# Moving a mask load, the first query projection and three VectorE steps in a four-stage transformer kernel

## The chip, the cores and the metric

The kernel runs on one NeuronCore of one Trainium2 chip. The metric is the device time of one execution in microseconds (us). Each core has TensorE (PE in the profile, its weight loads PEld), VectorE (DVE), ScalarE (ACT), GpSimd (POOL) and SyncE (SP), which here issues every DMA. Each engine runs its own list of instructions in order and waits on semaphores.

## The reference, cut to what matters

The program computes four residual updates of x (16 batches x 256 tokens x 256 features), with a context of 16 x 256 x 512:

```python
x = x + tanh(g_xattn[0]) * depool(layernorm(x), ctx, ...)         # stage A
x = x + tanh(g_ffn[0])   * coupled_mlp(layernorm(x), ...)         # stage B, 3 cycles
x = x + tanh(g_xattn[1]) * cross_attention(ctx, layernorm(x), mask)   # stage C
x = x + tanh(g_ffn[1])   * lowrank_ffn(layernorm(x))              # stage D
```

The change touches stage C and its start. There, for each of the 16 batches:

```python
src_trans = (src @ W_src.T + b_src) * src_mask[:, :, None]     # key half and value half
tgt_trans = (tgt @ W_tgt.T + b_tgt) * tgt_mask[:, :, None]     # query
scores = q @ k.T / sqrt(32)  (8 heads);  masked with -inf;  softmax
x_out = concat([tgt, attn @ v]) @ W_out.T + b_out
```

## The kernel before, in words

**Stage B** works on pairs of 512-token groups in slots 0 to 12 (`slot_b(p)`, PAIRS = 12, NG = 8 groups). Each slot runs the four layers of a small network on PE and ACT and `update_b(p-1, u)` on DVE for the two groups u of the pair before. When a group has had its three cycles, PE transposes it back (`back_b(n)`) and DVE adds it to x (`x_b(n)`).

**Stage C** has one body per batch b on each engine (`body_c(b)`), which pipelines three batches. To multiply float32 operands, each is split into a high part (fp32r) and a low part (the rest). For batch b the steps are:

- PE transposes the context (`ctxT_c`) and the normed x (`xnT_c`); ACT copies the high parts; DVE subtracts for the low parts (`ctxL_c`, line 2005, and `xnL_c`, line 2012).
- PE computes keys (`k_c`), values (`v_c`) and queries (`q_c`), all through `in_parts` (line 1444). `k_c(b)` needs both `ctxL_c(b)`; `q_c(b)` needs `xnL_c(b)`.
- DVE adds the bias and multiplies by the mask (`biased`, line 1998): `(bank + bias) * mask_b[b % 2]` for keys and for queries. It waits for the mask of its batch, `c_mask_in`.
- POOL splits the result into high and low parts (`split_k`, lines 741 and 743; `split_q`, lines 749 and 751).
- SP copies the parts head by head into `c_stack` (`stack_c`, line 555, 12 DMAs of 128 KB) and the row of mask penalties (`masks_c`, line 563, the last piece), after which PE may run `scores_c(b, 0)` (line 1493).
- DVE takes the maxima (`maxima_c`, line 2031), ACT the exponentials with their sums (`sums_c`, line 1006), and two rows with the shift go through `rows_c` (PE 1503, ACT 1022, SP 570) back into `c_stack`. PE computes the transposed scores (`scoresT_c`, line 1516), ACT the probabilities, PE `update_c` and `out_c`.

In the body of batch b, the mask of batch b+2 is used for the first time by the keys of batch b+2, at the end of DVE's body:

```python
                shift_c(b, 1)
                ...
                if ahead:
                    biased(c_kT, bank[4], bk_col, b + 2, c_k_ps, c_k_ok, c_k_split, 2 * (b + 2))
                    xnL_c(b + 2)
```

DVE's next body begins with `updateL_c(b, 0)` (line 2017), which PE's `rows_c(b, 1)` waits for, and `maxima_c(b+1, 0)`.

SP's list of one batch is written out by hand: `mask_in(b+2)` (line 529, 128 KB, one mask row for all partitions), `rows_c(b-1, 1)`, eight DMAs of `stack_c(b+1)`, `rows_c(b, 0)`, four more, `masks_c(b+1)`, `stream_c(b+3)` (line 538, 512 KB of context). `stack_c(b+1)` waits until `scoresT_c(b-1, 1, 1)` has read the buffer. `mask_in(b)` waits only for queries and keys of batch b-2, which have that buffer.

**Between B and C**, PE runs slot 11, `k_c(0)`, `q_c(0)`, slot 12 (layer 3, `back_b(4)`, `back_b(5)`, layer 4), `v_c(0)`, `ctxT_c(1)`, `back_b(6)`, `k_c(1)`, `xnT_c(1)`, then the first body. `back_b(4)` waits until DVE has finished both `biased` of batch 0, since it uses a bank of theirs.

Of the kernel before, what the change touches and what calls it, by code (L numbers as in the profile page):

```python
# [27 lines left out]
B, S, D, DC = 16, 256, 256, 512  # L28
# [7 lines left out]
NG = B * S // GROUP  # L36
# [82 lines left out]
def need(eng, sem, count):  # L119

    if isinstance(count, int) and count <= 0:
        return
    eng.wait_ge(sem, count)
# [49 lines left out]
def build(nc, x, ctx_in, lens, mask, g_xattn, g_ffn, w_in, b_in, g_res, g_init,  # L173
# [7 lines left out]
    with ExitStack() as whole:  # L181
        def sb(name, shape, dt=F32, stack=whole):
            return stack.enter_context(nc.sbuf_tensor(name, shape, dt))

        def sem(name):
            return whole.enter_context(nc.semaphore(name))

        banks = whole.enter_context(nc.psum_tensor("bank", [P, 8, 512], F32))
        bank = [banks[:, i, :] for i in range(8)]
# [27 lines left out]
        bk_col = sb("bk_col", [P, DK])  # L217
        bq_col = sb("bq_col", [P, DK])
# [97 lines left out]
        with ExitStack() as st:  # L316
# [26 lines left out]
            c_kT = sb("c_kT", [P, DK, S], F32, st)  # L343
            c_qT = sb("c_qT", [P, DK, S], F32, st)
# [4 lines left out]
        with ExitStack() as st:  # L349
# [53 lines left out]
        c_k_ps, c_k_ok, c_q_ps, c_q_ok, c_v_ps, c_vraw, c_v_ok = (sem("c_" + n) for n in (  # L403
            "kT_in_psum", "kT_ready", "qT_in_psum", "qT_ready", "v_in_psum", "v_biased", "v_ready"))
        c_k_split, c_qhi_ok, c_qlo_ok, c_stack_in = (sem("c_" + n) for n in (
            "k_parts_ready", "q_high_ready", "q_low_ready", "stacks_in"))
# [22 lines left out]
        def row_on_all(v):  # L429
            return v.partition_broadcast(P)  # L430
# [59 lines left out]
        def _(sp):  # L490
# [35 lines left out]
            def mask_in(b):  # L526
                need(sp, c_q_ok, b - 1)
                need(sp, c_k_ok, b - 1)
                sp.dma_start(mask_b[b % 2][:], row_on_all(mask[b])).then_inc(c_mask_in[b % 2], 16)
# [30 lines left out]
            def masks_c(b, s):  # L560
                if b < 2:
                    sp.wait_ge(s_ones, 16 * (b + 1))
                sp.dma_start(
                    c_stack[s][MASK_ROW:MASK_ROW + 1, 1, :, :, :].rearrange("p j g t -> p (j g) t").bitcast(F32),
                    neg_row[b:b + 1, :].unsqueeze(1).to_broadcast([1, QH * DK, S])).then_inc(c_stack_in, 16)
# [12 lines left out]
            masks_c(0, 0)  # L578
            stream_c(2, 0)
            for b in range(B):  # L580
                if b + 2 < B:
                    mask_in(b + 2)
                if b > 0:
                    rows_c(b - 1, 1 - b % 2, 1)
                if b + 1 < B:
                    stack_c(b + 1, 1 - b % 2, (0, 1))
                rows_c(b, b % 2, 0)
                if b + 1 < B:
                    stack_c(b + 1, 1 - b % 2, (2,))
                    masks_c(b + 1, 1 - b % 2)  # L590
                if b + 3 < B:
                    stream_c(b + 3, 1 - b % 2)
            rows_c(B - 1, 1, 1)
# [19 lines left out]
        def _(pool):  # L613
# [124 lines left out]
            def split_k(b):  # L738
                need_alone(pool, c_k_ok, b + 1, s_passed)
                need_alone(pool, c_stack_in, 16 * STACK_DMAS * b, s_passed)  # L740
                nc.gpsimd.tensor_copy(c_parts[:, K_HI, :, :], c_kT[:]).then_inc(c_k_split, 1)  # L741
                need(pool, c_k_split, 2 * b + 1)
                nc.gpsimd.tensor_tensor(c_parts[:, K_LO, :, :], c_kT[:], c_parts[:, K_HI, :, :].bitcast(F32),
                                        ALU.subtract).then_inc(c_k_split, 1)

            def split_q(b):
                need_alone(pool, c_q_ok, b + 1, s_passed)
                need_alone(pool, c_stack_in, 16 * STACK_DMAS * b, s_passed)
                nc.gpsimd.tensor_copy(c_parts[:, Q_HI, :, :], c_qT[:]).then_inc(c_qhi_ok, 1)
                need(pool, c_qhi_ok, b + 1)  # L750
                nc.gpsimd.tensor_tensor(c_parts[:, Q_LO, :, :], c_qT[:], c_parts[:, Q_HI, :, :].bitcast(F32),
                                        ALU.subtract).then_inc(c_qlo_ok, 1)
# [14 lines left out]
            def split_v1():  # L767
# [3 lines left out]
                pool.wait_ge(s_v1, 1)  # L771
                nc.gpsimd.tensor_tensor(v1_lo[:], v1_sb[:], v1_hi[:].bitcast(F32), ALU.subtract).then_inc(s_v1, 1)

            split_k(0)
            split_q(0)
            pool.wait_ge(s_scaled, 5)
            bias_c(0)
            split_k(1)
# [362 lines left out]
        def _(pe):  # L1141
# [306 lines left out]
            def k_c(b, s, dst=4, parts=range(DK)):  # L1448
                need(pe, c_ctxL_ok, 2 * b + 2)
                turned = [[c[s][:, f, :] for f in range(FK)] for c in (c_ctxT, c_ctxL)]  # L1450
                for m in parts:
                    weights = [[w[:, f, m * P:(m + 1) * P] for f in range(FK)] for w in wsrcT]
                    op = in_parts(bank[dst][:, m * S:(m + 1) * S], weights, turned)
                if DK - 1 in parts:
                    op.then_inc(c_k_ps, 1)
# [19 lines left out]
            def q_c(b, s, dst=5):  # L1475
                need(pe, c_xnL_ok, b + 1)
                for m in range(DK):
                    weights = [[w[:, c, m * P:(m + 1) * P] for c in range(DK)] for w in wtgtT]
                    op = in_parts(bank[dst][:, m * S:(m + 1) * S], weights,
                                  [[x[:, c, :] for c in range(DK)] for x in c_xnT[b % XNS]])  # L1480
                op.then_inc(c_q_ps, 1)
# [169 lines left out]
            slot_b(PAIRS - 1)  # L1651
            pe.wait_ge(s_wsplit, 2 * WT_BANKS)
            pe.wait_ge(c_ctxL_ok, 2)
            k_c(0, 0, 7)
            q_c(0, 0, 6)
            slot_b(PAIRS)
            v_c(0, 0, 0, 3)
            v_c(0, 0, 1, 3)
# [74 lines left out]
        def _(dve):  # L1733
# [89 lines left out]
            def rows(t, count):  # L1823
                return x_sb[:, t:t + count, :].rearrange("p k d -> p (k d)")
# [52 lines left out]
            def x_b(n):  # L1877
                dve.wait_ge(b_back, n + 1)
                for h in range(2):
                    xh = rows(GT * n + 2 * h, 2)  # L1880
                    op = v.scalar_tensor_tensor(xh, bank[back_banks(n)[h]][:], gates[:, 1:2], xh, ALU.mult, ALU.add)
                op.then_inc(b_x2, 1)
# [72 lines left out]
            def slot_b(p):  # L1955
                units = units_at(p)
                if p in (PAIR_ROUND - 1, PAIR_ROUND):
                    xn_b(group_of(p + 1, 0))
                    xn_b(group_of(p + 1, 1))
                if leaves(p - 2):  # L1960
                    x_b(group_of(p - 2, 0))
                    x_b(group_of(p - 2, 1))
                if units:
                    ahead_a(units[0])
                    finish_a(units[0])
                offset_b(p - 1)
                update_b(p - 1, 0)
                if p == PAIRS:
                    v_c(0, 3)
                    ctxL_c(1, 1, 1)  # L1970
                    ctxL_c(1, 1, 0)
                    update_b(p - 1, 1)
                    return
                if len(units) > 1:
                    ahead_a(units[1])
                update_b(p - 1, 1)
                if len(units) > 1:
                    finish_a(units[1])
                if leaves(p - 2):
                    stats_b(group_of(p - 2, 0))  # L1980
                    stats_b(group_of(p - 2, 1))
# [10 lines left out]
            def biased(dst, src_bank, col, b, ps, ok, used, use_count):  # L1992

                need(dve, c_mask_in[b % 2], 16 * (b // 2 + 1))
                need(dve, ps, b + 1)
                need(dve, used, use_count)
                for m in range(DK):
                    op = v.scalar_tensor_tensor(dst[:, m, :], src_bank[:, m * S:(m + 1) * S], col[:, m:m + 1],  # L1998
                                                mask_b[b % 2][:], ALU.add, ALU.mult)
                op.then_inc(ok, 1)  # L2000

            def ctxL_c(b, s, h, src=4):
                need(dve, c_ctxT_ok, 2 * b + 2 - h)
                need(dve, c_v_ps, b - 1)
                v.tensor_tensor(c_ctxL[s][:, 2 * h:2 * h + 2, :].rearrange("p c t -> p (c t)"), bank[src + h][:],
                                c_ctxT[s][:, 2 * h:2 * h + 2, :].rearrange("p c t -> p (c t)").bitcast(F32),
                                ALU.subtract).then_inc(c_ctxL_ok, 1)
# [146 lines left out]
            ctxL_c(0, 0, 0, 7)  # L2154
            slot_b(PAIRS - 1)
            xnL_c(0, 6)
            biased(c_kT, bank[7], bk_col, 0, c_k_ps, c_k_ok, c_k_split, 0)
            biased(c_qT, bank[6], bq_col, 0, c_q_ps, c_q_ok, c_qlo_ok, 0)
            slot_b(PAIRS)
            biased(c_kT, bank[4], bk_col, 1, c_k_ps, c_k_ok, c_k_split, 2)  # L2160
            xnL_c(1)
            x_b(NG - 2)
            over_batches(body_c)
            updateL_c(B - 1, 1, 1)
            xn_d(2)
# [53 lines left out]
```

## Time and profile before

| | |
|---|---|
| median of 3 runs | 692.38 us (692.32 to 695.85) |
| the profiled execution's own time | 692.38 us |
| its span, first to last instruction | 689.8 us |
| mean granted TensorE clock | 0.988 of full speed |
| PE / PEld busy | 640.4 us (93%) / 457.6 us (66%) |
| DVE / ACT / POOL busy | 476.5 (69%) / 444.9 (64%) / 217.4 us (32%) |
| stages A and B, about | 0 to 254 us |
| end of B and start of C | 254 to 281 us |
| stage C's batches | 281 to 600 us |
| stage D | 600 to 690 us |

A timeline row gives the start in us from the span's start, the length in us, the engine (SPq, PEq: its queue), the line, what is written from what, the number of instructions merged (x), and in brackets the idle time before it and who ended it. A merged row's length is that of the whole group.

### The profile page before, as it was taken

Reading aid. Unit: us, or ns where it says so; the run is one execution under the profiler, and the core shown is the slowest. Engines: PE = TensorE matmul, PEld = TensorE weight load, DVE = VectorE, ACT = ScalarE, POOL = GpSimd, SP = SyncE. Lnnn points to the kernel's source line nnn. Section 1 sums busy time; section 2 is a strip of 40 time slices with the busy share of each in tenths; the row PEclk is TensorE's granted clock in tenths of the full one; section 3 lists DMA queues with packets and bytes.
Section 4 is the critical chain, followed back from the end, with each engine's and each line's share of the span. In section 5 each row is a group of like instructions: output and inputs, shape, how many; then the busy total and the mean of one; then the engine's idle time right before and its main releaser. Section 6 shows DMA issues by size and latency. Waiting matters only on the chain.

```text
span 689.8 us, 12470 instructions
## 1 busy us (share of the span) xinstructions
PE 640.4 (93%) x4101; PEld 457.6 (66%) x4101; DVE 476.5 (69%) x1061; ACT 444.9 (64%) x1188; POOL 217.4 (32%) x313
## 2 busy tenths in 40 slices
PE   5988899999999998799999999999999986899997
PEld 3754555555544456788888888888788865555654
DVE  7973857776766859678888887787677886252522
ACT  7766655535545543777888878887787867445452
POOL 6574424210123303124444332333332220142110
PEclk9999999999999999799999999999999999899999
DMA  8831106501000005444444555345345440001112
GB/s 270 245 100 62 61 32 148 87 1 62 1 0 1 0 1 132 97 102 124 108 116 121 132 133 132 88 108 130 98 108 131 95 94 2 0 7 56 49 45 92
DMA packets 47986, 58.11 MB, mean 84 GB/s; under 512 B 13393, under 2 KB 26547, under 8 KB 47923
## 3 DMA queue, kind: packets, MB, share of 16 engines
q1 hardware_dynamic: 47922, 57.33, 31.6%
q8 instruction: 33, 0.54, 0.3%
q14 instruction: 31, 0.25, 0.1%
HBM read 27.46 MB, written 4.19 MB: 46 GB/s over the span
## 4 chain that ended last, share of the span: by engine, by line
PE 60%; SPq 15%; ACT 8%; DMA 6%; DVE 5%; issue 4%; POOL 3%; DVEq 0%; POOLq 0%; ACTq 0%
SPq L555 13%; PE bank L1224 12%; PE bank L1444 7%; PE bank L1236 6%; PE bank L1516 4%; PE bank L1685 4%; ACT c_junk L1006 4%; PE bank L1200 3%; PE bank L1675 3%; DMA c_stack<-c_rows 3%; PE bank L1204 2%; DMA c_stack<-neg_row 2%; PE bank L1493 2%; PE bank L1676 2%; PE bank L1533 2%
## 5 line engine op out<-in xcount | busy, mean ns | idle before, releaser
L1006 ACT ACTIVATE c_junk<-bank,c_nmx 128x256 bf16<-128x256 f32 x256 | 117.0, 475 | 11.3 <-DVE c_nmx L2031 11.3
L1224 PE MATMUL bank<-b_o,cw 128*128 128x512 f32 x192 | 90.6, 603 | 1.8 <-ACT b_o L865 1.8
L2031 DVE TENSOR_REDUCE c_nmx<-bank 128x4 f32<-128x1024 f32 x64 | 76.3, 1215 | 3.0 <-PE bank L1493 2.7
L841 ACT ACTIVATE b_h<-bank,cb 128x512 f32<-128x512 f32 x48 | 32.8, 686 | 51.0 <-PE bank L1224 51.0
L1123 ACT ACTIVATE d_h<-bank,b_col 128x512 f32<-128x512 f32 x64 | 39.6, 686 | 39.4 <-PE bank L1676 39.3
L1028 ACT ACTIVATE c_pT<-bank 128x1024 f32<-128x1024 f32 x64 | 61.5, 1013 | 5.0 <-PE bank L1516 4.9
L1224 PEld LDWEIGHTS bank<-b_o,cw 128*128 128x128 f32 x192 | 34.3, 190 | 43.4 <-issue 39.6
L1516 PE MATMUL bank<-c_stack 99*128 99x256 f32 x256 | 46.0, 310 | 11.7 <-DMA c_stack<-c_rows 8.5
L1006 ACT ACTIVATION_READ_ACCUMULATOR c_junk<-bank,c_nmx 128x1 f32 x256 | 53.2, 208 | 0.0
L644 POOL TENSOR_SCALAR n_tmp<-n_mv 128x2 f32<-128x2 f32 x16 | 3.7, 231 | 151.0 <-DVE n_mv L1771 151.0
L1516 PEld LDWEIGHTS bank<-c_stack 99*128 99x128 f32 x256 | 35.4, 197 | 21.2 <-DMA c_stack<-c_rows 14.3
L1493 PEld LDWEIGHTS bank<-c_stack 97*128 97x128 f32 x256 | 32.4, 189 | 17.2 <-DMA c_stack<-neg_row 6.9
L1236 PE MATMUL bank<-b_h,cw 128*128 128x512 f32 x96 | 43.7, 594 | 0.0
L1493 PE MATMUL bank<-c_stack 97*128 97x256 f32 x256 | 39.0, 295 | 4.7 <-DMA c_stack<-neg_row 4.7
L1200 PE MATMUL bank<-winT,a_xsT 128*128 128x256 f32 x128 | 35.2, 400 | 2.8 <-ACT a_xsT L820 1.7
L1868 DVE TENSOR_SCALAR b_tt<-b_tt,k_tt,b_kb 128x256 f32<-128x256 f32 x48 | 20.3, 465 | 25.1 <-ACT b_tt L857 25.1
L2037 DVE TENSOR_TENSOR c_fix<-c_inv,c_sum 128x8 f32<-128x8 f32 x32 | 16.9, 529 | 29.6 <-ACT c_inv L1016 29.6
L1533 PE MATMUL bank<-c_pT,c_v 128*32 128x256 f32 x512 | 34.3, 385 | 2.2 <-ACT c_rows L1022 0.8
L741 POOL CAST c_parts<-c_kT 128x512 fp32r<-128x512 f32 x16 | 9.8, 611 | 80.0 <-DVE c_kT L1998 58.9
L1685 PE MATMUL bank<-d_h,u_sb 128*64 128x256 f32 x256 | 32.9, 388 | 0.8 <-ACT d_h L1123 0.8
L847 ACT ACTIVATE b_h<-bank,cb 128x512 f32<-128x512 f32 x24 | 16.5, 687 | 24.9 <-PE bank L1236 24.9
L2075 DVE CAST d_pT<-bank 64x256 fp32r<-64x256 f32 x16 | 6.7, 421 | 37.2 <-PE bank L1582 37.1
(226 smaller groups left out, 1642.8 us busy)
## 6 DMA issues: line engine op xcount, KB each, us to landing
c_stack<-c_parts SPq DMA_DIRECT2D x192, 128.0 KB
a_ctx<-in_ctx SPq DMA_DIRECT2D x16, 512.0 KB, 3.7
c_ctx<-in_ctx SPq DMA_DIRECT2D x16, 512.0 KB, 3.7
out_x<-x_sb SPq DMA_DIRECT2D x7, 512.0 KB, 2.9
x_sb<-in_x SPq DMA_DIRECT2D x3, 1024.0 KB, 11.1
mask_b<-in_mask_BxS_fk SPq DMA_DIRECT2D x16, 128.0 KB, 3.6
x_sb<-in_x SPq DMA_DIRECT2D x2, 512.0 KB, 5.9
wsrc_raw<-in_L_xattn_W_src SPq DMA_DIRECT2D x1, 1024.0 KB, 6.3
```

Source lines behind the costliest of these rows:

```text
L555: sp.dma_start(c_stack[s][c * HD:(c + 1) * HD, :, j, :, :].rearrange("p a g t -> p a (g t)").bitcast(F32), c_parts[j * HD:(j + 1) * HD, fi ...
L1006: op = nc.scalar.activation(c_junk[:, tc, j, :], scores(tc)[:, j, :], ACT.Exp, bias=c_nmx[hg][:, tc, j:j + 1], accum_out=c_sum[hg][:, tc, ...
L1028: nc.scalar.activation(c_pT[hg][:, :, q * S:(q + 1) * S], scores(q), ACT.Exp).then_inc(c_pT_ok, 1)
L1200: mm(dst, a_xsT[b % 2][:, c, k * P:(k + 1) * P], winT[:, c, :], start=c == 0, stop=False)
L1224: op = mm(bank[2 * u + h][:], cw1[:, c, h * P:(h + 1) * P], b_o[n % LANES][:, c, :], start=c == 0, stop=c == DK - 1)
L1236: op = mm(bank[4 + u][:], cw2[:, c, :], b_h1[u][:, c, :], start=i == 0, stop=i == DK - 1)
L1444: op = mm(dst, still[a][f], moving[b][f], start=i == 0 and f == 0, stop=i == len(PRODUCTS) - 1 and f == chunks - 1)
L1493: op = mm(scores(tc)[:, j, :], c_stack[s][0:MASK_ROW + 1, 0, j, hg, tc * P:(tc + 1) * P], c_stack[s][0:MASK_ROW + 1, 1, j, hg, :], start=T ...
L1516: op = mm(scores(q)[:, j, :], c_stack[s][rows, 1, j, hg, q * P:(q + 1) * P], c_stack[s][rows, 0, j, hg, :], start=True, stop=True)
L1533: op = mm(bank[6][j * HD:(j + 1) * HD, hg * S:(hg + 1) * S], c_v[s][:, q, h * HD:(h + 1) * HD], c_pT[hg][:, j, q * S:(q + 1) * S], start=q ...
L1685: op = mm(bank[6][half * RANK:(half + 1) * RANK, 0:HALF], u2_sb[:, 2 * j + e, :], d_h[j % 2][:, e, half * HALF:(half + 1) * HALF], start=j ...
L2031: v.tensor_reduce(c_nmx[hg][:, tc, :], scores(tc), AXIS.X, ALU.max, negate=True)\
```

## The change

Four edits, none of which adds or removes an instruction: SP's `mask_in(b + 2)` moves from the start of a batch's list to behind `masks_c(b + 1)`; POOL splits the query of batch 0 ahead of the key; PE computes the query of batch 0 ahead of the key (they exchange banks 6 and 7, on PE and in DVE's two `biased` steps); and on DVE the two `ctxL_c(1)` move from between `v_c(0)` and `update_b(11, 1)` to behind slot 12, followed by `x_b(6)`, which moves ahead of `biased` and `xnL_c` of batch 1.

```diff
@@ SP
             for b in range(B):
-                if b + 2 < B:
-                    mask_in(b + 2)
                 if b > 0:
                     rows_c(b - 1, 1 - b % 2, 1)
...
                     masks_c(b + 1, 1 - b % 2)
+                if b + 2 < B:
+                    mask_in(b + 2)
                 if b + 3 < B:
                     stream_c(b + 3, 1 - b % 2)
@@ POOL
+            split_q(0)
             split_k(0)
-            split_q(0)
@@ PE
-            k_c(0, 0, 7)
-            q_c(0, 0, 6)
+            q_c(0, 0, 7)
+            k_c(0, 0, 6)
             slot_b(PAIRS)
@@ DVE, slot_b(PAIRS)
                     v_c(0, 3)
-                    ctxL_c(1, 1, 1)
-                    ctxL_c(1, 1, 0)
                     update_b(p - 1, 1)
                     return
@@ DVE, between the stages
             xnL_c(0, 6)
-            biased(c_kT, bank[7], bk_col, 0, c_k_ps, c_k_ok, c_k_split, 0)
-            biased(c_qT, bank[6], bq_col, 0, c_q_ps, c_q_ok, c_qlo_ok, 0)
+            biased(c_qT, bank[7], bq_col, 0, c_q_ps, c_q_ok, c_qlo_ok, 0)
+            biased(c_kT, bank[6], bk_col, 0, c_k_ps, c_k_ok, c_k_split, 0)
             slot_b(PAIRS)
+            ctxL_c(1, 1, 1)
+            ctxL_c(1, 1, 0)
+            x_b(NG - 2)
             biased(c_kT, bank[4], bk_col, 1, c_k_ps, c_k_ok, c_k_split, 2)
             xnL_c(1)
-            x_b(NG - 2)
             over_batches(body_c)
```

## Rows read from the trace of the kernel before

**Rows 1.** The page's part 4, the chain that ended last, by line.

```profile
SPq L555 13%; PE bank L1224 12%; PE bank L1444 7%; PE bank L1236 6%; PE bank L1516 4%; PE bank L1685 4%; ACT c_junk L1006 4%; PE bank L1200 3%; PE bank L1675 3%; DMA c_stack<-c_rows 3%; PE bank L1204 2%; DMA c_stack<-neg_row 2%; PE bank L1493 2%; PE bank L1676 2%; PE bank L1533 2%
```

**Rows 2.** Busy time by stretch: one batch of stage C (clock, DMA share, GB/s last).

```profile
321.90:340.90 19.00, 18.69 (x165) 16.50 (x164) 16.30 (x40) 15.62 (x50) 7.57 (x12) 1.00 0.48 119
```

**Rows 3.** The chain of waits, 330 to 341 us: start, length, what.

```profile
334.13 1.14 PE bank L1493 x8
...
340.18 0.64 PE bank L1516 x4
...
340.89 0.64 SPq L555
```

**Rows 4.** Timeline of SP's queue: batches 0, 2 and 13 of its list.

```profile
291.31 0.74 SPq L563 DMA_DIRECT2D c_stack<-neg_row  x1
...
321.89 5.13 SPq L555 DMA_DIRECT2D c_stack<-c_parts  x8
...
331.14 0.73 SPq L563 DMA_DIRECT2D c_stack<-neg_row  x1
331.92 0.44 SPq L538 DMA_DIRECT2D c_ctx<-in_ctx  x1
332.47 0.41 SPq L529 DMA_DIRECT2D mask_b<-in_mask_BxS_fk  x1
...
545.36 0.74 SPq L563 DMA_DIRECT2D c_stack<-neg_row  x1
```

**Rows 5.** Timeline of DVE, the same three batches.

```profile
296.57 2.35 DVE L2031 TENSOR_REDUCE c_nmx<-bank 128x4 f32<-128x1024 f32 x2
...
332.79 0.88 DVE L1998 SCALAR_TENSOR_TENSOR c_kT<-bank,bk_col,mask_b 128x256 f32<-128x256 f32 x2
...
334.94 2.35 DVE L2031 TENSOR_REDUCE c_nmx<-bank 128x4 f32<-128x1024 f32 x2
...
548.69 2.35 DVE L2031 TENSOR_REDUCE c_nmx<-bank 128x4 f32<-128x1024 f32 x2
```

**Rows 6.** DMA: landing of all masks and contexts; traffic from 333.6 to 335.4 us.

```profile
DMA to landing us min/median/max: 3.3/3.6/6.9
...
c_ctx<-in_ctx SPq DMA_DIRECT2D x16, 512.0 KB, 3.7
...
DMA packets 382, 0.60 MB, mean 335 GB/s; under 512 B 26, under 2 KB 150, under 8 KB 382
```

**Rows 7.** Timeline of PE between stages B and C.

```profile
253.77 1.04 PE L1444 MATMUL bank<-c_ctxT,wsrcT_hi 128*128 128x256 f32 x4
...
258.58 1.08 PE L1242 MATMUL bank<-b_h,cw 128*64 128x512 f32 x4
...
268.87 0.75 PE L1444 MATMUL bank<-c_ctxT,wsrcT_hi 128*128 128x256 f32 x4 [0.70 <-DVE c_ctxT_lo L2005]
```

**Rows 8.** Timeline of DVE between stages B and C.

```profile
255.91 0.68 DVE L2012 TENSOR_TENSOR c_xnT_lo<-bank,c_xnT_hi 128x512 fp32r<-128x512 f32 x1
...
263.63 0.73 DVE L1868 TENSOR_SCALAR b_tt<-b_tt,k_tt,b_kb 128x256 f32<-128x256 f32 x2
...
267.54 1.28 DVE L2005 TENSOR_TENSOR c_ctxT_lo<-bank,c_ctxT 128x512 fp32r<-128x512 f32 x2
268.74 0.72 DVE L1868 TENSOR_SCALAR b_tt<-b_tt,k_tt,b_kb 128x256 f32<-128x256 f32 x2
...
272.11 0.88 DVE L1998 SCALAR_TENSOR_TENSOR c_kT<-bank,bk_col,mask_b 128x256 f32<-128x256 f32 x2
...
273.71 1.40 DVE L1881 SCALAR_TENSOR_TENSOR x_sb<-bank,gates,x_sb 128x512 f32<-128x512 f32 x2
...
275.03 2.35 DVE L2031 TENSOR_REDUCE c_nmx<-bank 128x4 f32<-128x1024 f32 x2
```

**Rows 9.** A stretch of the first batch (columns as Rows 2), and PE in it.

```profile
284.00:286.00 2.00, 0.82 (x4) 0.32 (x2) 1.36 (x3) 1.79 (x7) 0.00 (x0) 0.50 0.88 205
...
286.00 1.23 PE L1444 MATMUL bank<-c_ctxT,wsrcT_hi 128*128 128x256 f32 x4 [1.19 <-DVE c_ctxT_lo L2005]
```

## The prediction

> **What bounds the kernel now.** I read the page's chain first, then the chain of waits batch by batch, then the timelines of SP, DVE and PE beside each other. The chain puts its largest share, 13%, on SP issuing line 555 [rows 1], the copies of key and query parts into the score buffer. That queue belongs to stage C. PE is nearly full there at the same time: 18.69 of 19.00 us in one batch, at full clock [rows 2]. So a batch of stage C has no spare time, and a wait put into its ring costs what it lasts.
>
> The ring of a batch, with T the moment at which SP issues `masks_c` (T = 331.14), is this. The buffer is complete at the latest when PE starts `scores_c`, at 334.13 = T + 2.99 [rows 3]. DVE runs `biased` on the keys two batches ahead at 332.79, then `xnL_c` and `updateL_c`, and starts the maxima at M = 334.94 [rows 5]; `biased` to maxima is 2.15 us. PE's `rows_c`, queued behind the scores, needs that `updateL_c`; then PE runs without a gap to `scoresT_c`, 340.18, which frees the buffer, and SP starts the next twelve copies at 340.89 [rows 3]. That is M + 5.95, and the 13 other starts that I read are also 5.9 to 6.3 us behind their maxima. SP itself needs 331.14 - 321.89 = 9.25 us from the first copy to `masks_c` [rows 4]. Ring: 9.25 + (M - T) + 5.95, here M - T = 3.80.
>
> M - T, read for the 14 batches b = 0 to 13 from the two timelines, is 5.26 in the first (291.31 to 296.57), 3.33 in the last (545.36 to 548.69), 3.80 in the one shown [rows 4, 5], and 53.7 us in sum.
>
> **Edit 1, the mask load.** It removes nothing and adds nothing. Before, the mask for the keys of batch b+2 is issued a whole batch ahead of use, behind the context (332.47, used about 19 us later). Now it is issued right behind `masks_c` of the same batch, where `stream_c` stood: T + 0.78 [rows 4]. The instruction that uses it, `biased` on the keys, started at 332.79 = T + 1.65 [rows 5]. So DVE now waits for a DMA that has just been issued. `mask_in`'s own wait was met long before, and SP issues as many DMAs as it did before each `rows_c`; nothing on SP is gained.
>
> When does it land? Upper end: the mask's own median, 3.6 us [rows 6], which gives T + 4.38; in those loads 512 KB of context stood ahead of it. Lower end: it is queued behind the 12 copies and the penalty row, which land by T + 2.99 [rows 3]; I take T + 3.0. Between them: a context landed 3.7 us after its issue, and 128 KB instead of 512 KB is 0.39 MB less, 1.2 us at the 335 GB/s of such a stretch [rows 6], so 2.5 us, T + 3.3. From the mask's own row, less the 0.52 MB ahead of it: 332.47 + 3.6 - 1.56 = 334.51 = T + 3.4. I take T + 3.4, by two rows against one that has other traffic in it.
>
> The Trainium skill ("DMA: Bandwidth & Descriptors", section "Anatomy of one DMA") gives a fixed 2.0 us plus bytes over 436 GB/s, fitted on GpSimd's path. An estimate by that page is 2.3 us, a landing at T + 3.1 and about 20 us for this edit instead of the 24.7 below; the rows here, with copies queued ahead, all stand above it.
>
> Queued on DVE behind the waiting `biased` are `xnL_c`, `updateL_c` and the maxima; PE's `rows_c`, `q_c`, `v_c` and `scoresT_c` wait for these, ACT's sums too, and SP's next copies wait for `scoresT_c`. So M becomes landing + 0.05 + 2.15: M - T = 5.6 us. The rest of the ring hangs on M, and DVE comes to `biased` with the same distance behind M, so nothing absorbs it. 14 x 5.6 - 53.7 = **+24.7 us**; ends: 14 x 5.2 - 53.7 = +19.1, 14 x 6.58 - 53.7 = +38.4.
>
> **Edit 2, query ahead of key on PE.** Before, `k_c(0)` starts at 253.77 and both are done at 258.58 [rows 7]. `q_c(0)` needs `xnL_c(0)`, which DVE ends at 255.91 + 0.68 = 256.59 [rows 8]; `k_c` was what covered this. Now both wait: +2.9 us. `back_b(4)` waits for both `biased` steps, so layer 4, the tanh and `update_b(11, 0)` move by 2.9.
>
> **Edit 3, POOL's order** follows the new order of arrival; SP waits for both splits, so it costs nothing by itself (at worst one split of 1.9 us, in the ends).
>
> **Edit 4, DVE's order.** From 263.63 DVE is busy without a gap to 272.11: an update, `v_c`, the `ctxL_c` pair (267.54), the second update (268.74) [rows 8]. The same work with the pair last ends the pair at 272.05 instead of 268.8, +3.3. `k_c(1)` starts when the pair is done (268.87, it waited for it [rows 7]). With edit 2: 272.05 + 2.9 + 0.05 = 275.0, 6.1 later. From `k_c(1)`'s start to the end of `xnL_c(1)` it was 268.87 to 273.80, 4.9 us. `x_b(6)`, 1.40 us [rows 8], then stood ahead of the first maxima and is now hidden in PE's time. First maxima: 275.0 + 4.9 = 279.9 instead of 275.03 [rows 8]: **+4.9 us** for edits 2 to 4 together, with the clock at full speed.
>
> PE now stands still for some 4 us between `back_b(6)` and `k_c(1)`, and 2.4 us ahead of `q_c(0)`. In the first batch the granted clock is 0.50 (the 1.2 GHz level) beside idle gaps such as the 1.19 us at 286.00; there four matmuls of line 1444 take 1.23 us instead of 0.75 [rows 9, 7] and follow each other at nearly twice the distance. If `k_c(1)` runs at that level it takes 2.9 us more, which is on the path; the pair at 253 us would add up to 1.5. I count the first and not the second: **+7.8 us**, ends +4.9 and +9.3.
>
> **Sum:** 24.7 + 7.8 = 32.5. The profiled execution took 692.38 us, 2.6 more than its span, and is itself the median; nothing outside the span changes. 692.4 + 32.5 = 724.9, I say 725. With all low ends 716, with all high ends 740.
>
> **Rivals.**
> (a) The clock falls inside the batches too. For it: PE now stands still for about 1.5 us in each batch, between `scores_c` and `rows_c`, and gaps of 1.2 us lie in the 0.50 stretch [rows 9]. Against: the clock was 1.00 through batches with shorter gaps [rows 2], and most of the rest of the batch is solid work. The 5 us of PE work from M to the next copies would take up to twice as long; if some 2.7 us are lost in 4 to 6 of the 14 batches, 11 to 16 us more: 738.
> (b) The mask is hidden: it lands before DVE needs it, or the delay of the maxima is absorbed. Against: `biased` starts 0.9 us after the new issue, and no mask landed in under 3.3 us [rows 4 to 6]. Left is the start of stage C: 700.
> (c) Neither matters, as DVE's and PE's orders give back what they take: 692. PE's fullness [rows 2] speaks against it.
> (d) Faster: the stage boundary gains. `x_b(6)` no longer stands between `xnL_c(1)` and the first maxima (1.40 us [rows 8]), the first batch's gaps close and with them its half-clock stretch, of which about 1.7 us are on the chain. It decides if `k_c(1)` isn't late, and the mask must be hidden too: 689. Row 268.87 [rows 7], where PE already waits for the pair that is moved back, speaks against it.
>
> **Chances.** Forecast 0.65, (a) 0.20, (b) 0.08, (c) 0.04, (d) 0.03. No change can be told within 0.5%, 3.5 us. Slower: 0.65 + 0.20 + 0.08 = 0.93; same 0.04; faster 0.03. The range takes in the low ends of the forecast and rival (a): 714 to 744; (b), (c), (d) and the far part of (a) are left out, some 0.2.
>
> **What would show it.** In the profile after, DVE's keys (line 1998) should wait for the DMA of `mask_b`, about 1.8 us in each of 14 batches, some 25 us in all; SP should issue the mask 0.78 us behind the penalty row; maxima should start 5.6 us behind that row and SP's next copies 5.9 behind the maxima. Between the stages PE should wait for `xnL_c` at 254 us and about 4 us for the `ctxL_c` pair, and the first maxima should come near 283 us. It is wrong if DVE doesn't wait for `mask_b`; its size is wrong if the landing isn't between T + 3.0 and T + 4.4, or if the batches' clock is below 1.00.

## The result: 8.2% slower, and what the profile after shows

The changed kernel takes 750.60 us (745.89 to 752.90), the kernel before 692.59 us beside it: a ratio of 1.0817, 95% interval 1.0753 to 1.0883, or 58 us more. The forecast was 725 us with a range up to 744. The direction and the wait were right, the size was not. The profiled execution took 742.66 us and has a span of 740.7 us; the four others lie above it, so the trace shows somewhat less than the median's loss.

The page's own rows say where to look. In its part 1, PE's share fell to 88% although its busy time rose by 14 us (640.4 before); in part 5 (columns: busy, mean ns, idle before and who ended it) the key step, which is nowhere among the costliest waits before, now has 62.5 us of idle time in front of it.

```profile
PE 654.5 (88%) x4101; PEld 471.7 (64%) x4101; DVE 476.7 (64%) x1061; ACT 445.9 (60%) x1188; POOL 217.5 (29%) x313
...
L1996 DVE SCALAR_TENSOR_TENSOR c_kT<-bank,bk_col,mask_b 128x256 f32<-128x256 f32 x32 | 14.0, 480 | 62.5 <-DMA mask_b<-in_mask_BxS_fk 56.9
```

In the list of waits (total us, times, longest) the wait of the forecast is there 14 times, once for each batch, and with it PE's `rows_c`, which waits for the `updateL_c` that is queued behind the key step on DVE. Line numbers from 1968 on are 2 lower than before.

```profile
DVE c_kT L1996 <- DMA mask_b<-in_mask_BxS_fk: 56.9, 14, 5.5
...
PE bank L1503 <- DVE c_upT_lo L2015: 35.3, 15, 3.1
```

**One batch of stage C.** The same batch that the forecast used (before: T = 331.14, keys at 332.79, maxima at 334.94, next copies at 340.89 [rows 3 to 5]) has T = 344.76 now. SP's queue:

```profile
344.76 0.74 SPq L563 DMA_DIRECT2D c_stack<-neg_row  x1
345.61 0.37 SPq L529 DMA_DIRECT2D mask_b<-in_mask_BxS_fk  x1
346.03 0.42 SPq L538 DMA_DIRECT2D c_ctx<-in_ctx  x1
...
358.26 5.43 SPq L555 DMA_DIRECT2D c_stack<-c_parts  x8
```

DVE in it:

```profile
349.48 0.88 DVE L1996 SCALAR_TENSOR_TENSOR c_kT<-bank,bk_col,mask_b 128x256 f32<-128x256 f32 x2 [3.90 <-DMA mask_b<-in_mask_BxS_fk]
350.27 0.68 DVE L2010 TENSOR_TENSOR c_xnT_lo<-bank,c_xnT_hi 128x512 fp32r<-128x512 f32 x1
350.87 0.41 DVE L2015 TENSOR_TENSOR c_upT_lo<-bank,c_upT 128x256 fp32r<-128x256 f32 x1
351.20 2.35 DVE L2029 TENSOR_REDUCE c_nmx<-bank 128x4 f32<-128x1024 f32 x2
```

And PE, with the scores at 347.22 and then nothing until `updateL_c` (350.87) is done:

```profile
347.22 1.21 PE L1493 MATMUL bank<-c_stack 97*128 97x256 f32 x8
351.43 0.27 PE L1503 MATMUL bank<-ident,c_shift 128*16 128x128 f32 x1 [3.00 <-DVE c_upT_lo L2015]
...
353.37 1.05 PE L1444 MATMUL bank<-wsrcT_hi,c_ctxT 128*128 128x256 f32 x4
...
355.90 0.64 PE L1516 MATMUL bank<-c_stack 99*128 99x256 f32 x4
```

The order is as forecast: the mask is issued 0.85 us behind T, DVE stands still 3.90 us, and everything behind the key step is late. Two numbers differ. The mask came in at about T + 4.7 and not T + 3.4. And four matmuls of line 1444 take 1.05 us at 353.37, against 0.64 in the same place before:

```profile
336.72 0.64 PE L1444 MATMUL bank<-wsrcT_hi,c_ctxT 128*128 128x256 f32 x4
```

That is the clock. Busy time by stretch (PE, PEld, DVE, ACT, POOL, then granted clock, DMA share, GB/s):

```profile
350.00:352.00 2.00, 0.57 (x5) 0.60 (x6) 2.00 (x4) 0.26 (x1) 1.50 (x2) 1.00 0.02 7
352.00:354.00 2.00, 2.00 (x13) 2.00 (x12) 1.88 (x3) 1.55 (x7) 1.72 (x4) 0.61 0.01 2
354.00:356.00 2.00, 2.00 (x11) 2.00 (x11) 1.48 (x4) 2.00 (x10) 1.31 (x2) 0.54 0.01 2
356.00:358.00 2.00, 2.00 (x19) 2.00 (x18) 1.25 (x1) 1.54 (x5) 1.94 (x2) 1.00 0.00 0
```

After the 3.0 us in which PE stood still, the clock is at its lower level for part of the next solid work, and the copies come 358.26 - 351.20 = 7.06 us behind the maxima instead of 5.95.

**The account of the profiled execution**, with the terms of the forecast's ring read for all 14 batches of both traces:

| term | before | after | difference | forecast |
|---|---|---|---|---|
| first maxima | 275.03 | 282.80 | +7.8 | +7.8 |
| T to maxima, sum of 14 | 53.7 | 88.7 | +35.0 | +24.7 |
| maxima to next copies, sum of 14 | 83.7 | 92.6 | +8.9 | 0 |
| first copy to T, sum of 13 | 125.9 | 124.4 | -1.5 | 0 |
| sum | | | +50.2 | +32.5 |

The spans differ by 740.7 - 689.8 = 50.9 us. The waits on `mask_b`, 56.9 us or 4.1 each, are more than the 35.0 us they cost, and more than the 1.8 us each of the forecast: DVE reached the key step at T + 0.8 here (349.48 - 3.90 = 345.58), not at T + 1.65. Nine of the 14 batches have a mean clock of 0.75 or 0.76 between maxima and copies, and in these the distance is 7.05 to 7.07 us, once 6.43; in the other five it is 5.95, as in the kernel before [rows 3, 5]. The idle gap ahead of `rows_c` does not decide it alone: the next batch has 3.02 us of it and a clock of 1.00 from maxima to copies.

```profile
374.64 0.27 PE L1503 MATMUL bank<-ident,c_shift 128*16 128x128 f32 x1 [3.02 <-DVE c_upT_lo L2015]
```

### The profile page after: what moved, and what is told of

Same layout as the page of the kernel before. It is cut to its first block and busy times, and to the rows that moved or that the text cites. A ratio compares the mean times of both kernels' runs of the same rounds, so it can differ in the third digit from the quotient of the medians.

```text
span 740.7 us, 12470 instructions
## 1 busy us (share of the span) xinstructions
PE 654.5 (88%) x4101; PEld 471.7 (64%) x4101; DVE 476.7 (64%) x1061; ACT 445.9 (60%) x1188; POOL 217.5 (29%) x313
## 5 line engine op out<-in xcount | busy, mean ns | idle before, releaser
L841 ACT ACTIVATE b_h<-bank,cb 128x512 f32<-128x512 f32 x48 | 32.8, 686 | 51.0 <-PE bank L1224 51.0
L1996 DVE SCALAR_TENSOR_TENSOR c_kT<-bank,bk_col,mask_b 128x256 f32<-128x256 f32 x32 | 14.0, 480 | 62.5 <-DMA mask_b<-in_mask_BxS_fk 56.9
L1503 PE MATMUL bank<-ident,c_shift 128*16 128x128 f32 x32 | 8.8, 274 | 36.8 <-DVE c_upT_lo L2015 35.3
L1022 ACT CAST c_rows<-bank 16x128 fp32r<-16x128 f32 x32 | 8.0, 251 | 51.8 <-PE bank L1503 51.8
L1200 PE MATMUL bank<-winT,a_xsT 128*128 128x256 f32 x128 | 35.3, 400 | 2.8 <-ACT a_xsT L820 2.3
L1533 PE MATMUL bank<-c_pT,c_v 128*32 128x256 f32 x512 | 35.9, 400 | 1.6 <-ACT c_rows L1022 0.8
```

Source lines behind the costliest of these rows:

```text
L841: nc.scalar.activation(b_h1[u][:, h, :], bank[2 * u + h][:], ACT.Gelu, bias=cb1[:, h:h + 1]).then_inc(b_ok[0], 1)
L1200: mm(dst, a_xsT[b % 2][:, c, k * P:(k + 1) * P], winT[:, c, :], start=c == 0, stop=False)
L1533: op = mm(bank[6][j * HD:(j + 1) * HD, hg * S:(hg + 1) * S], c_v[s][:, q, h * HD:(h + 1) * HD], c_pT[hg][:, j, q * S:(q + 1) * S], start=q ...
```

## The experiments

Twelve kernels ran in three groups, each group beside new runs of the kernel before. As its median went from 691.7 to 694.5 us between groups, ratios are compared and not times.

| kernel | median us | ratio to before | 95% interval |
|---|---|---|---|
| the change | 750.60 | 1.0817 | 1.0753 to 1.0883 |
| boundary_only | 698.94 | 1.0106 | 1.0054 to 1.0158 |
| qk_only | 695.17 | 1.0061 | 1.0040 to 1.0083 |
| dve_only | 695.07 | 1.0044 | 1.0022 to 1.0066 |
| mask_only | 736.86 | 1.0627 | 1.0568 to 1.0686 |
| stream_first | 742.76 | 1.0761 | 1.0708 to 1.0815 |
| small_stream | 723.61 | 1.0463 | 1.0409 to 1.0517 |
| small_mask | 704.00 | 1.0144 | 1.0115 to 1.0174 |
| mask_mid | 698.63 | 1.0103 | 1.0029 to 1.0177 |
| warm_pe | 727.23 | 1.0508 | 1.0457 to 1.0559 |
| after_warm | 738.26 | 1.0653 | 1.0617 to 1.0688 |
| after_warm_small | 726.11 | 1.0464 | 1.0429 to 1.0499 |
| best_try | 687.63 | 0.9911 | 0.9888 to 0.9934 |

**boundary_only**: the mask load back in its old place, the other three edits kept.

```diff
 # the kernel after, SP's list
             for b in range(B):
+                if b + 2 < B:
+                    mask_in(b + 2)
...
                     masks_c(b + 1, 1 - b % 2)
-                if b + 2 < B:
-                    mask_in(b + 2)
```

> The kernel after with the mask load back at the start of SP's list: edits 2 to 4 alone. Theory 1 (the parts add up: boundary +7.8 us as read from the first maxima, 275.03 to 282.80, the rest is the mask load): 700 us, no wait of the keys on mask_b, first maxima near 282.8, batches as before (M - T about 3.8, copies 5.95 behind the maxima, clock 1.00). Rival (the later start disturbs the batches as well, and part of the loss in them is due to the boundary): over 705 us, with clock below 1.00 in some batches.

It costs 1.1%. The first maxima are at 282.05, no key step waits for a mask, T to maxima sums to 54.8 us and the distance from maxima to copies is 5.94 to 5.97 us in all batches but one with 6.28, as before. The disturbance does not spread into the batches. PE at the boundary:

```profile
269.72 1.09 PE L1304 MATMUL bank<-ident,b_o 128*128 128x128 f32 x8 [0.26 <-DVE b_o L1875]
274.82 1.22 PE L1444 MATMUL bank<-c_ctxT,wsrcT_hi 128*128 128x256 f32 x4 [4.01 <-DVE c_ctxT_lo L2003]
275.84 1.05 PE L1444 MATMUL bank<-c_ctxT_lo,wsrcT_hi 128*128 128x256 f32 x4
```

The 4.01 us between `back_b(6)` and `k_c(1)` are there, and `k_c(1)` runs at the lower clock level (1.05 for four matmuls) just as counted. The other fall, ahead of `q_c(0)`, did not come in this trace (clock 1.00 from 256 to 260 us). In the trace of the change it came, with the clock at 0.50 from 258 to 260 us, and `k_c(1)` started later, but its first four matmuls at full clock:

```profile
257.08 0.77 PE L1444 MATMUL bank<-c_xnT_hi,wtgtT_hi 128*128 128x256 f32 x2 [2.41 <-DVE c_xnT_lo L2010]
...
276.46 0.74 PE L1444 MATMUL bank<-c_ctxT,wsrcT_hi 128*128 128x256 f32 x4 [4.01 <-DVE c_ctxT_lo L2003]
```

**mask_only**: the kernel before with edit 1 alone.

```diff
 # the kernel before, SP's list
             for b in range(B):
-                if b + 2 < B:
-                    mask_in(b + 2)
...
                     masks_c(b + 1, 1 - b % 2)
+                if b + 2 < B:
+                    mask_in(b + 2)
```

> The kernel before with the mask load moved: edit 1 alone. Theory 1: the same 14 waits on mask_b as in the kernel after (57 us), M - T about 6.3 us in each batch (sum 88 to 90), about half of the batches with the clock at 0.76 between maxima and copies and 1.1 us longer there; 735 to 743 us, and 7 to 8 us under the kernel after. Rival (the boundary's shift is what lets the clock fall in the batches): clock 1.00 in nearly all, 725 to 730 us.

It costs 6.3%, with 59.0 us of waits on `mask_b`:

```profile
DVE c_kT L1998 <- DMA mask_b<-in_mask_BxS_fk: 59.0, 14, 5.6
```

T to maxima sums to 90.3 us and the clock is at 0.62 to 0.76 between maxima and copies in nine batches (7.0 to 8.2 us there). So the mask load alone brings both the wait and the fall of the clock. The two parts multiply to 1.0627 x 1.0106 = 1.074. That is just under the interval of 1.0817 (from 1.0753), but the product is itself uncertain by some 0.008, so a further loss of the whole change is neither shown nor needed.

**mask_mid**: as mask_only, but the load directly behind `rows_c(b, 0)`.

```diff
 # mask_only, SP's list
                 rows_c(b, b % 2, 0)
+                if b + 2 < B:
+                    mask_in(b + 2)
                 if b + 1 < B:
                     stack_c(b + 1, 1 - b % 2, (2,))
                     masks_c(b + 1, 1 - b % 2)
-                if b + 2 < B:
-                    mask_in(b + 2)
```

> Edit 1 alone but with the mask load 3.4 us earlier in the same batch: directly behind rows_c(b, 0), ahead of the last four copies. Theory 1 (what costs is only that the mask lands behind the keys' step): landing about T - 3.0 + 3.8 = T + 0.8, before the keys' step at T + 1.2 to 1.6, so no wait and 692 to 696 us (the 0.4 us of its issue now stand ahead of the last copies: up to 14 x 0.4 = 6 us where SP's list is the limit). Rival (loading the mask in the batch of its use is bad in itself, by its traffic beside the copies): over 705 us.

The wait on `mask_b` is gone and 5.2 of the 6.3% with it: the mask must land ahead of its use, and an issue 3.1 us ahead of T, 3.9 us sooner than in mask_only, does it. The 1.0% that are left put the time above the 692 to 696 us of the expectation. They fit the load's new place ahead of the last four copies, here in SP's queue:

```profile
330.34 0.34 SPq L529 DMA_DIRECT2D mask_b<-in_mask_BxS_fk  x1
330.79 2.58 SPq L555 DMA_DIRECT2D c_stack<-c_parts  x4
333.41 0.73 SPq L563 DMA_DIRECT2D c_stack<-neg_row  x1
```

From the first copy to T it is 131.1 us for 13 batches instead of 125.9, 0.4 us in each on average, and T to maxima sums to 56.3 instead of 53.7: together 7.8 us. The old place, behind the penalty row and a batch ahead, is where the load costs neither.

**small_stream**: why does the mask land so late? The context behind it is cut to 16 of 128 partitions.

```diff
 # mask_only
+                if b < 3:
                     sp.dma_start(c_ctx[s][:], ctx_dram[b]).then_inc(c_ctx_in[s], 16)
+                else:
+                    sp.dma_start(c_ctx[s][0:16], ctx_dram[b][0:16]).then_inc(c_ctx_in[s], 16)
```

> Edit 1 alone, and the context of batches 3 to 15 is loaded for 16 of 128 partitions only (64 KB instead of 512 KB; this part of the computation is left out). It tells why the mask lands 3.8 us after its issue and not 2.5. Theory A (the context, issued 0.4 us behind the mask, shares the DMA engines with it): landing 2.5 to 3.0 us after issue, M - T 5.0 to 5.5 instead of 6.3, 10 to 17 us less than mask_only, more if the clock stays up. Theory B (it is the backlog of the copies ahead and a fixed part of each load): landing still 3.6 to 3.9 us, the time within 3 us of mask_only.

The landing is that of theory A. From the answer on its DMAs (KB each, median us to landing):

```profile
mask_b<-in_mask_BxS_fk SPq DMA_DIRECT2D x16, 128.0 KB, 3.0
```

The median landing goes from 3.8 to 3.0 us, T to maxima from 90.3 / 14 = 6.5 to 79.0 / 14 = 5.6 us per batch, the ratio from 1.063 to 1.046. The context behind the mask is delayed in its turn: it lands 4.6 us after its issue in mask_only and 3.7 in the kernel before [rows 6]. The 5.6 us is the forecast's number by luck: the key steps start at T + 3.9 and not T + 3.45, and from them to the maxima it is 1.72 us and not 2.15. And the clock falls here too:

```profile
PE bank L1506 <- DVE c_upT_lo L2020: 23.6, 14, 2.1
```

The gap ahead of `rows_c` is now 1.7 us in the mean, close to the 1.5 that the forecast worked out, and yet in six of 14 batches the mean clock between maxima and copies is 0.74 to 0.77. The distance sums to 89.3 us instead of the 83.7 before.

**stream_first**: context first, mask second.

```diff
 # mask_only, SP's list
                     masks_c(b + 1, 1 - b % 2)
-                if b + 2 < B:
-                    mask_in(b + 2)
                 if b + 3 < B:
                     stream_c(b + 3, 1 - b % 2)
+                if b + 2 < B:
+                    mask_in(b + 2)
```

> mask_only with the context load (512 KB) ahead of the mask instead of behind it. small_stream showed that the load behind the mask costs it 0.8 us. Theory A1 (the two share the engines whichever is first): the mask lands at T + 1.35 + 3.6 = T + 4.95 as in the kernel before, M - T about 6.7 (sum 94): 4 to 8 us more than mask_only. Theory A2 (order decides, and a load ahead costs its whole 512 KB): the same landing or later. A landing before T + 4.4 would refute both and make the mask first the worse order.

The mask's median landing is 3.3 us from an issue at about T + 1.35, so T + 4.65: what the mask gains by being first (0.5 us) the context behind it takes back. T to maxima sums to 91.8 us, where 94 was expected. The time is 1.3%, some 9 us, above mask_only, a little more than the expected 4 to 8; the two profiled executions differ by only 0.6 us of span (738.7 and 738.1), so they do not show where it goes.

**small_mask**: mask_only with the mask itself cut to 16 partitions.

```diff
 # mask_only
+                if b < 2:
                     sp.dma_start(mask_b[b % 2][:], row_on_all(mask[b])).then_inc(c_mask_in[b % 2], 16)
+                else:
+                    sp.dma_start(mask_b[b % 2][0:16, :], mask[b].partition_broadcast(16)).then_inc(c_mask_in[b % 2], 16)
```

> mask_only with the masks of batches 2 to 15 loaded for 16 of 128 partitions only (16 KB instead of 128 KB; this part of the computation is left out). Theory F (most of the mask's 3.0 us without a context behind it is a fixed part of a load, and its size matters little): landing 2.5 to 3.3 us after its issue even with the 512 KB behind it, M - T 5.0 to 5.9, 722 to 732 us. Theory B (the landing is held by the traffic around it, not by its own size): landing 3.5 us or more, time within 5 us of mask_only.

Both theories miss; the load lands far sooner than either says:

```profile
c_ctx<-in_ctx SPq DMA_DIRECT2D x16, 512.0 KB, 3.4
mask_b<-in_mask_BxS_fk SPq DMA_DIRECT2D x2, 128.0 KB, 7.0
mask_b<-in_mask_BxS_fk SPq DMA_DIRECT2D x14, 16.0 KB, 1.6
```

The key step in one batch, with T = 334.52:

```profile
336.95 0.88 DVE L2001 SCALAR_TENSOR_TENSOR c_kT<-bank,bk_col,mask_b 128x256 f32<-128x256 f32 x2 [0.90 <-DMA mask_b<-in_mask_BxS_fk]
```

It starts at T + 2.4, so the forecast's lower end of T + 3.0, by which the mask is held by the copies ahead of it, does not hold for a small load. With the same backlog ahead and the same 512 KB behind, 16 KB are there after 1.6 us and 128 KB after 3.8. The size of this load matters more than any rate of such a stretch gives: 0.11 MB at 335 GB/s [rows 6] is 0.34 us. What makes the load of one 1 KB row to all 128 partitions so slow (its 128 pieces, its single source, or its place in the queues) was not tried.

**warm_pe**: mask_only with work for PE in its gap.

```diff
 # mask_only, scores_c
+                    again = 2 + tc if hg == 0 and 1 <= b < B - 1 else 1
-                    for j in range(QH):
+                    for j in [j for _ in range(again) for j in range(QH)]:
                         op = mm(scores(tc)[:, j, :], ...)
```

> mask_only with PE kept busy in its new gap: in the batches 1 to 14 the matmuls of the first half of the scores are issued twice for the first tile and three times for the second (same operands, same bank, some 1.7 us more PE work while DVE waits for the mask). Theory 1 (the clock falls in the batches because PE stands still between scores and rows_c; each fall costs 1.1 us or more between maxima and copies): clock 1.00 between maxima and copies in all or nearly all batches, copies 5.95 us behind the maxima everywhere, M - T as in mask_only (6.1 to 6.6), so 10 to 15 us less than mask_only: 722 to 728 us although work was added. Rival (the longer distance is not due to the clock but to the added waits of the ring): the distance stays at 7.1 in half of the batches and the time at 735 us or above.

1.0627 falls to 1.0508, some 8 us, with 12 matmuls more in each of 14 batches. PE in one batch, where the gap ahead of `rows_c` is 1.62 us instead of 3.0:

```profile
338.76 2.65 PE L1494 MATMUL bank<-c_stack 97*128 97x256 f32 x20
343.04 0.27 PE L1504 MATMUL bank<-ident,c_shift 128*16 128x128 f32 x1 [1.62 <-DVE c_upT_lo L2018]
```

From maxima to copies it is 5.94 to 6.04 us in eleven batches, 6.72 in one at full clock and 7.06 and 7.07 in the two where the clock still falls, while T to maxima is nearly what it was (88.5 us in sum, 90.3 before). So it was the clock that made the distance longer, apart from the one batch with 6.72, whose cause is open.

**after_warm** and **after_warm_small**: the whole change with the repeated matmuls, then also with the small context.

```diff
 # the kernel after: warm_pe's edit (after_warm); and small_stream's edit too (after_warm_small)
+                    again = 2 + tc if hg == 0 and 1 <= b < B - 1 else 1
...
+                    sp.dma_start(c_ctx[s][0:16], ctx_dram[b][0:16]).then_inc(c_ctx_in[s], 16)
```

> The whole change, with warm_pe's repeated score matmuls in batches 1 to 14. Theory 1 (the loss is mask wait + clock + boundary, and the parts add): mask_only lost 10 us by warm_pe, so this is 736 to 742 us against 750.6, with the copies 5.95 us behind the maxima in nearly all batches. Rival (the whole change has another loss of its own, since 750.6 is 7 us above what mask_only's 736.9 and boundary_only's +6.4 give): it stays at 745 or above.

> after_warm with the context of batches 3 to 15 loaded for 16 partitions only (64 KB; this part of the computation is left out). Both terms that the prediction sized wrongly are taken away: the clock's falls and the load behind the mask. Theory 1: what is left is the prediction's own sum, M - T 5.6 us in each batch and the boundary: 722 to 728 us. If it stays above 732 a third term is missing in the account.

1.0817 becomes 1.0653 and then 1.0464. The clock in the batches is therefore worth some 1.6%, 11 us, and the traffic behind the mask 1.9%, 13 us. What is left, 4.6%, is 32 us, and the forecast said 32.5. That agreement is partly luck: in the trace of after_warm_small, T to maxima is 81.8 us (+28.1 for the forecast's +24.7) and the first maxima are at 280.30 (+5.3 for +7.8).

**qk_only** (edits 2 and 3) and **dve_only** (edit 4): the boundary taken apart. Of qk_only the lines on PE are shown.

```diff
 # qk_only: the kernel before
-            k_c(0, 0, 7)
-            q_c(0, 0, 6)
+            q_c(0, 0, 7)
+            k_c(0, 0, 6)
 # dve_only: the kernel before, DVE
-                    ctxL_c(1, 1, 1)
-                    ctxL_c(1, 1, 0)
                     update_b(p - 1, 1)
...
+            ctxL_c(1, 1, 1)
+            ctxL_c(1, 1, 0)
+            x_b(NG - 2)
             biased(c_kT, bank[4], bk_col, 1, c_k_ps, c_k_ok, c_k_split, 2)
             xnL_c(1)
-            x_b(NG - 2)
```

> The kernel before with edits 2 and 3 alone: query ahead of key for batch 0 on PE, DVE and POOL. Theory 1: PE waits 2.4 us or more for xnL_c, everything behind is 2.9 us later, 4 with the clock at half: first maxima at 278 to 279 instead of 275.0, 695.5 to 696.5 us. Rival (it is hidden, only DVE's reordering costs): first maxima at 275, 692.5 us.

> The kernel before with edit 4 alone: the ctxL pair behind the second update, x_b(6) ahead of the keys of batch 1. Theory 1: k_c(1) starts at 272.1 instead of 268.9; with x_b(6) hidden that puts the first maxima at 277, and at 279 to 280 if k_c(1) runs at half clock after its 4 us of idle time: 694.5 to 697 us. If this and qk_only add up to boundary_only (698.9) the two edits are independent; if each alone costs as much as both, they hide each other.

First maxima at 279.40 and 278.42, that is +4.4 and +3.4 us; in time 0.61 and 0.44%, together the 1.06% of boundary_only. Each edit costs, and in time they add; the first maxima, 7.0 us late in boundary_only, come a little sooner than the sum of 7.8.

**best_try**: a version that beats both.

```diff
 # the kernel before
-                need(sp, c_k_split, 2 * b + 2)
-                need(sp, c_qlo_ok, b + 1)
                 need(sp, c_sT_ps, 2 * TS * (b - 1))
                 if b < 2 and 0 in thirds:
                     sp.wait_ge(s_onerow, 1)
+                    if b == 0:
+                        sp.wait_ge(s_wT, WT_BANKS)
                     sp.dma_start(c_stack[s][MASK_ROW:...], one_rows...)
+                if b > 0:
+                    need(sp, c_k_split, 2 * b + 2)
+                    need(sp, c_qlo_ok, b + 1)
                 for c in thirds:
+                    if b == 0:
+                        need(sp, c_k_split, (1, 1, 2)[c])
+                        need(sp, (c_qhi_ok, c_qlo_ok, c_qlo_ok)[c], 1)
...
                 if first:
+                    x_b(NG - 2)
                     x_b(NG - 1)
...
             xnL_c(1)
-            x_b(NG - 2)
```

> An attempt to beat the kernel before, with its mask load and its order of query and key: SP's first copies of batch 0 wait only for the parts that they carry (the fill of ones waits only until the weights are turned), and x_b(6) moves behind the query step of batch 1. By the rows, SP's list starts 1.3 to 2.2 us earlier and the first maxima 1.2 us earlier: 0 to 2 us less than before, 690 to 692.5 us. Rival (the first batch hangs on other work, such as c_ctx or the half clock there): first maxima earlier but the first copies of batch 1 are not, 692 us.

It is 0.9%, some 6 us, faster than the kernel before, where 0 to 2 us were expected. SP's queue, then DVE, then two stretches of the first batch:

```profile
260.14 7.84 SPq L561 DMA_DIRECT2D c_stack<-c_parts  x12
268.02 0.75 SPq L569 DMA_DIRECT2D c_stack<-neg_row  x1
...
278.24 5.15 SPq L561 DMA_DIRECT2D c_stack<-c_parts  x8
```

```profile
273.01 2.35 DVE L2037 TENSOR_REDUCE c_nmx<-bank 128x4 f32<-128x1024 f32 x2
...
276.06 1.40 DVE L1887 SCALAR_TENSOR_TENSOR x_sb<-bank,gates,x_sb 128x512 f32<-128x512 f32 x2
```

```profile
282.00:286.00 4.00, 2.12 (x16) 1.86 (x17) 3.69 (x6) 3.54 (x13) 0.00 (x0) 1.00 0.60 138
286.00:290.00 4.00, 3.24 (x25) 2.86 (x24) 1.18 (x7) 3.91 (x12) 0.00 (x0) 1.00 0.61 136
```

The first maxima come 2.0 us sooner than at 275.03 [rows 8], batch 1's first copies 3.0 us sooner (281.19 before), and the stretch at half clock [rows 9] is gone: 1.00 throughout. So what rival (d) of the forecast hoped for, a first batch without its half-clock stretch, comes here by another route than the change's. The spans differ by 4.3 us; how much of it is the clock, and how much each of the two edits gives, was not measured.

## Why the prediction was wrong in size, step by step

- **The ring and its queues: right.** PE, ACT and SP hang on the maxima, and from maxima to copies it was 5.9 to 6.1 us wherever the clock was full, but for at most two of the 14 batches of a trace (6.3 to 6.7 us in those). All 14 waits came where they were put.
- **SP's place of the mask: right** within 0.07 us (T + 0.85 for T + 0.78).
- **The landing: this step failed.** I took T + 3.4, by subtracting the traffic ahead from two loads' times, and set aside the row of the load itself, which gives T + 4.38. Measured: key steps at T + 4.6 in the mean (3.8 to 5.7). The subtraction assumed that a load pays only for what is ahead of it, and by its bytes. small_stream shows that it pays 0.8 us for the load behind it (512 KB against 64), and small_mask that its own 128 KB cost 2.2 us against 16 KB. Even with 64 KB behind it the mask came at T + 3.9. My high end, T + 4.38, was too low as well, and my low end, T + 3.0, was no floor (T + 2.4 in small_mask). Cost: +35.0 us for +24.7.
- **`biased` to maxima, 2.15 us: slightly wrong**, 1.72 when DVE comes to it after a wait, in all 14 batches. That hid 14 x 0.43 = 6 us of the landing's error.
- **The clock in the batches: the second failed step**, given to rival (a) with 0.20. The gap that I worked out was 1.5 us, since it hangs on the landing; it was 3.0 in the batch shown and 2.4 in the mean (35.3 us, 15 times). But the step fails without that error too: in small_stream, with gaps of 1.7 us in the mean, the clock fell in six batches, so that putting it at nothing was wrong in itself. By the ratios of warm_pe and after_warm the clock is worth 8 to 11 us, by the trace +8.9; rival (a)'s price of 11 to 16 us was near, though made up otherwise (2.7 us in 4 to 6 batches; measured 1.1 us in eight and 0.5 in one). Its 738 us would still have been short, as it stood on the same landing.
- **The boundary: right in sum**, +7.8 us at the first maxima, and in this trace partly by luck. The fall ahead of `q_c(0)`, which I did not count, came, and `k_c(1)` started at 276.46 and not 275.0; its own fall cost less than the 2.9 us counted, as its first four matmuls still ran at full clock (0.74 us). In boundary_only, with the second fall alone, it was +7.0 us. In time the boundary measured 1.1%, 6 to 7 us.
- **Rivals (b), (c), (d)** did not come. mask_mid shows what (b) needed, a load 3.9 us sooner.
- **The page's figure** (the Trainium skill, "DMA: Bandwidth & Descriptors", "Anatomy of one DMA"): its estimate of 2.3 us for the mask load is 1.5 us under the measured 3.8, and 0.7 under the 3.0 with little behind it; the 1.6 us of 16 KB is under its fixed 2.0 us. It is fitted on GpSimd's path; here the measurements decide.

Open is why the four timed executions of the change (745.89 to 752.90) are longer than the profiled one (742.66). Their mean granted clock is 0.948 to 0.963 and the profiled one's 0.961. The longest has the lowest, which points to more falls of the clock, but the shortest of the four has 0.963, above the profiled one's, so that the clock does not explain it all. No trace of them was taken.

## What to carry to other kernels

A load that is moved from one batch ahead of its use to just before it costs its latency, less the time until the engine needs it, in each batch (here 2.5 of 3.8 us), if the engine that waits has steps queued behind it that others need; look for what stands behind the waiting instruction before looking at the load. Price such a load by the row of that same load in its old place (3.6 us here, 3.8 measured), rather than by subtracting traffic from it, and treat what is issued behind it as traffic too. And when a new wait leaves TensorE idle, price the clock with it: here the slower work came behind the idle time in nine of 14 batches.

## What was not expected of the hardware

- A 128 KB load of one row to all 128 partitions landed after 3.8 us with 512 KB issued 0.4 us behind it, after 3.0 us with 64 KB behind it, and a 16 KB one, to 16 partitions, after 1.6 us with 512 KB behind it.
- With gaps of 2.4 us in the mean ahead of `rows_c`, the clock fell in nine of 14 batches of the profiled execution, and with 1.7 us in the mean (small_stream) in six; in warm_pe (1.62 us in the batch shown) it fell in two, in after_warm in one.
- Twelve matmuls more per batch, repeating work already done, made a kernel 1.1% faster (1.0627 to 1.0508).
